# Who copies the projected queries, which banks the last groups use, and where two scale rounds stand

## The diff under test

The eight copies of projected queries all go to ScalarE (VectorE had the last two); the second half of the first group's exponentials stands behind the fourth copy, the first half ahead of it. Pair 6 is projected into another bank, the odd scores of the last group and the outputs trade banks, and the last two score rounds stand together. On VectorE the second group's sums are inverted before the third group's maxima, all maxima come before the first context copy, and the last two normalisations come before the dequantisations. Down scale rounds 2 and 3 stand behind the outputs, in banks of their own in place of a filler matmul, and their dequantisations behind the low-rank input's split; the up projection's banks and order follow. The table that spreads the scales is waited for with the key weights.

```diff
...
 QR_RING, TT_RING = 4, 3
-QP_ACT = 6
 POOL_ADDS = 7
...
         norm1_ready, norm1_ready_dve = sem("norm1_ready"), sem("norm1_ready_dve")
-        qp_full, qp_ready, qp_ready_dve = sem("qp_full"), sem("qp_ready"), sem("qp_ready_dve")
+        qp_full, qp_ready = sem("qp_full"), sem("qp_ready")
         pT_full, pT_ready, pv1_full = sem("pT_full"), sem("pT_ready"), sem("pv1_full")
...
         rope_bank = [bank[6 + n % 2] for n in range(NR)]
-        qp_bank, odd_bank = bank[4], [bank[i] for i in (5, 3, 5, 7, 0)]
-        out1, out1_mean = bank[6][:, 0:D], bank[6][:, D:D + 1]
+        qp_bank = [bank[i] for i in (4, 4, 4, 4, 4, 4, 6, 4)]
+        odd_bank = [bank[i] for i in (5, 3, 5, 7, 6)]
+        out1, out1_mean = bank[5][:, 0:D], bank[5][:, D:D + 1]
...
-        up_bank = [bank[i] for i in (0, 1, 4, 3, 5, 6, 7)]
+        up_bank = [bank[i] for i in (0, 1, 4, 5, 6, 7, 0, 3)]
         y_bank = bank[6:8]
...
         ups_bank = [bank[i] for i in (5, 4, 5, 4)]
-        dns_bank = bank[5]
+        dns_bank = [bank[i] for i in (7, 6, 7, 3)]
         w2s_bank = bank[5]
...
             load_out(4, 8, l_out[1])
-            load(ex_in[EXB:P], expand, l_tables)
+            load(ex_in[EXB:P], expand, l_kr)
             load(wkr_s[:], wkr, l_kr)
...
                 act.wait_ge(qp_full, i + 1)
-                sc.copy(qpT[:, i, :], qp_bank[:, i % 4 * P:(i % 4 + 1) * P]).then_inc(qp_ready, 1)
-            def exp1(g):
+                sc.copy(qpT[:, i, :], qp_bank[i][:, i % 4 * P:(i % 4 + 1) * P]).then_inc(qp_ready, 1)
+            def exp1(g, a=0, b=4):
                 act.wait_ge(nm1_ready, g + 1)
-                for k in range(*SGROUPS[g]):
+                for k in range(*SGROUPS[g])[a:b]:
                     ins = sc.activation(P1[:, k, :], score_of(k), ACT.Exp, bias=nm1[:, k:k + 1], scale=rv[2][:, 4:5], accum_out=rs1[:, k:k + 1])
-                ins.then_inc(exp1_done, 1)
+                if b == 4:
+                    ins.then_inc(exp1_done, 1)
...
+            act.wait_ge(l_kr, 32)
+            sc.copy(ex[EXB:P].rearrange("p k s -> p (k s)"), ex_in[EXB:P]).then_inc(expand_ready, 1)
             queries1(0)
-            act.wait_ge(l_tables, 32)
-            sc.copy(ex[EXB:P].rearrange("p k s -> p (k s)"), ex_in[EXB:P]).then_inc(expand_ready, 1)
             queries1(1)
...
             queries1(7)
+            exp1(0, 0, 2)
             projected1(3)
-            exp1(0)
+            exp1(0, 2, 4)
             projected1(4)
...
             exp1(1)
+            projected1(6)
             probs1(0)
+            projected1(7)
             exp1(2)
...
                 act.wait_ge(up1_full, k + 1)
-                sc.activation(h2T[:, k, :], up_bank[k % UPB][:, 0:P], ACT.Relu).then_inc(h2T_ready, 1)
+                sc.activation(h2T[:, k, :], up_bank[k][:, 0:P], ACT.Relu).then_inc(h2T_ready, 1)
             act.wait_ge(ha_full, 1)
...
                 if n == 0:
-                    dve.wait_ge(l_tables, 32)
+                    dve.wait_ge(l_tables, 16)
                 dve.wait_ge(qb_full, n + 1)
...
                 at = slice(b * 512, (b + 1) * 512)
-                v.scalar_tensor_tensor(WD[:, at], dnq[:, at], -7.5, dns_bank, ALU.add, ALU.mult).then_inc(dn_dequant, 1)
-            def projected1(i):
-                dve.wait_ge(qp_full, i + 1)
-                v.tensor_copy(qpT[:, i, :], qp_bank[:, i % 4 * P:(i % 4 + 1) * P]).then_inc(qp_ready_dve, 1)
+                v.scalar_tensor_tensor(WD[:, at], dnq[:, at], -7.5, dns_bank[b], ALU.add, ALU.mult).then_inc(dn_dequant, 1)
...
             rope_sum(7)
-            projected1(6)
+            over_sums1(1)
             maximum1(2)
-            projected1(7)
-            over_sums1(1)
             maximum1(3)
+            maximum1(4)
             contexts1(0)
-            maximum1(4)
             normalise1(2)
             contexts1(1)
+            normalise1(3)
+            normalise1(4)
             dequant_down(0)
-            normalise1(3)
             dequant_down(1)
-            normalise1(4)
-            dequant_down(2)
-            dequant_down(3)
             dve.wait_ge(o1_full, 1)
...
+            dequant_down(2)
+            dequant_down(3)
             dve.wait_ge(tb_ready, 1)
...
-                pe.wait_ge(l_kr, 16)
+                pe.wait_ge(l_kr, 32)
                 pe.wait_ge(w1s_ready, 2)
...
                     pe.wait_ge(up_dequant, 4)
-                elif n <= QP_ACT:
-                    pe.wait_ge(qp_ready, n)
+                elif n == 6:
+                    pe.wait_ge(qb_taken, 7)
                 else:
-                    pe.wait_ge(qp_ready_dve, n - QP_ACT)
+                    pe.wait_ge(qp_ready, min(n, 6))
                 for hf in range(2):
                     for e in range(2):
-                        ins = mm(qp_bank[64 * e:64 * e + 64, n % 4 * P:(n % 4 + 1) * P], wqrT_s[:, 2 * n + e, hf, :],
+                        ins = mm(qp_bank[n][64 * e:64 * e + 64, n % 4 * P:(n % 4 + 1) * P], wqrT_s[:, 2 * n + e, hf, :],
                                  qr[n % QR_RING][0:HALF, e, hf * P:(hf + 1) * P], hf == 0, hf == 1)
...
                     pe.wait_ge(qb_taken, NR)
-                if n == 7:
-                    pe.wait_ge(cxT_ready[0], 1)
-                pe.wait_ge(qp_ready, min(n + 1, QP_ACT))
-                if n >= QP_ACT:
-                    pe.wait_ge(qp_ready_dve, NR - QP_ACT if n == NR - 1 else n - QP_ACT + 1)
+                pe.wait_ge(qp_ready, n + 1)
                 for e in range(2):
...
                 if g == 0:
-                    pe.wait_ge(qb_taken, NR - 1)
+                    pe.wait_ge(exp1_done, 3)
                     pe.wait_ge(gated, 2)
                 for p in range(SGROUPS[g][0] // 2, SGROUPS[g][1] // 2):
-                    ins = mm(bank[6][:, 0:D + 1], cxT[:, p, :], N2[:, p, :], p == 0, p == HP - 1)
+                    ins = mm(bank[5][:, 0:D + 1], cxT[:, p, :], N2[:, p, :], p == 0, p == HP - 1)
                 if g == NSG - 1:
...
                 if b == 0:
-                    pe.wait_ge(exp1_done, 3)
-                else:
-                    pe.wait_ge(dn_dequant, b)
-                mm(dns_bank, ex[EXB:LUR, 2 + b // 2, :], lu_slots[EXB:LUR, b % 2 * 512:(b % 2 + 1) * 512]).then_inc(dns_full, 1)
+                    pe.wait_ge(exp1_done, 4)
+                if b == 1:
+                    pe.wait_ge(exp1_done, 5)
+                if b == 2:
+                    pe.wait_ge(dn_dequant, 1)
+                if b == 3:
+                    pe.wait_ge(cxT_ready[3], 1)
+                mm(dns_bank[b], ex[EXB:LUR, 2 + b // 2, :], lu_slots[EXB:LUR, b % 2 * 512:(b % 2 + 1) * 512]).then_inc(dns_full, 1)
...
             scores1(6)
+            scores1(7)
             values1(0)
-            scores1(7)
             probs1(1)
...
             values1(1)
+            probs1(2)
             down_scales(0)
-            probs1(2)
             outputs1(1)
-            down_scales(1)
             probs1(3)
             probs1(4)
+            down_scales(1)
             values1(2)
...
             values1(4)
-            down_scales(2)
             outputs1(2)
-            down_scales(3)
             outputs1(3)
             outputs1(4)
-            keep_warm(1, bank[3])
+            down_scales(2)
+            down_scales(3)
...
             def up_main(k):
-                if k >= UPB:
-                    pe.wait_ge(h2T_ready, k - UPB + 1)
+                if k == 5:
+                    pe.wait_ge(dn_dequant, 3)
+                if k == 6:
+                    pe.wait_ge(h2T_ready, 1)
+                if k == 7:
+                    pe.wait_ge(dn_dequant, 4)
                 for c in range(DC):
...
                         pe.wait_ge(xT4_ready, c + 1)
-                    mm(up_bank[k % UPB][:, 0:P], WUv[:, c, k * P:(k + 1) * P], xT4[:, c, :], c == 0, False)
+                    mm(up_bank[k][:, 0:P], WUv[:, c, k * P:(k + 1) * P], xT4[:, c, :], c == 0, False)
             def up_lora(k):
-                mm(up_bank[k % UPB][:, 0:P], lu_slots[0:XAB, k * P:(k + 1) * P], xa_slots[:], False, True).then_inc(up1_full, 1)
+                mm(up_bank[k][:, 0:P], lu_slots[0:XAB, k * P:(k + 1) * P], xa_slots[:], False, True).then_inc(up1_full, 1)
...
             mm(bank[2][XAR:XAR + LRP, 0:P], std3[:], ident).then_inc(xa_full, 1)
-            for k in range(2, UPB - 1):
+            for k in range(2, 5):
                 up_main(k)
...
             pe.wait_ge(xa_ready, 1)
-            up_lora(0)
-            up_lora(1)
-            up_main(UPB - 1)
-            for k in range(2, UPB):
+            for k in range(5):
                 up_lora(k)
-            up_main(HC - 1)
-            up_lora(HC - 1)
+            for k in range(5, HC):
+                up_main(k)
+                up_lora(k)
...
```

## The computation

```python
# second attention: 16 heads, 192 rope channels per query head, 64 latent channels per key
q_hk = (hidden_q @ Wq.T).reshape(Bv, Sv, H, K)
q_big = jnp.einsum('bshk,hkq->bshq', q_hk, w_kc_q)
q_big = _apply_rope(q_big, sin_q[None, :, None, :], cos_q[None, :, None, :])
kv_r = _apply_rope(kv_c, sin_k[None], cos_k[None])
q_r = jnp.einsum('bshq,hqr->bhsr', q_big, W_qr)
k_r = jnp.einsum('bld,hdr->bhlr', kv_r, W_kr)
scores = jnp.einsum('bhsr,bhlr->bhsl', q_r, k_r)
attn = jax.nn.softmax(scores, axis=-1)
ctx_c = jnp.einsum('bhsl,bld->bhsd', attn, kv_r)
ctx_lat = jnp.einsum('bhsd,hkd->bhsk', ctx_c, w_kc_kv)
return ctx_lat.transpose(0, 2, 1, 3).reshape(Bv, Sv, H * K) @ Wo.T
...
# second feed-forward
w_up = ((w_up_q - 7.5) * repeat(w_up_scale, 64)).T      # w_down likewise
x2 = jax.nn.relu(x1 @ w_up + b_up + x1 @ w_up_lora_a @ w_up_lora_b)
y2 = x2 @ w_down + b_down + x2 @ w_down_lora_a @ w_down_lora_b
```

## Where the time went without the edit

| what | value |
|---|---|
| time, median of 3 runs (lowest to highest) | 93.94 us (92.67 to 94.1) |
| the profiled execution's own time | 94.01 us |
| its span, slowest core (all cores) | 92.2 us (89.4 to 92.2) |
| busy share of the span: TensorE, VectorE, ScalarE, GpSimd | 89%, 67%, 48%, 36% |
| TensorE, 55 to 61 us: busy, granted clock | 6.00 of 6.00 us, 1.00 |
| TensorE, 61 to 65 us | 1.93 of 4.00 us, 0.91 |
| TensorE, 65 to 70 us | 5.00 of 5.00 us, 0.50 |
| TensorE, 70 to 73 us | 2.77 of 3.00 us, 0.82 |
| one dequantisation of the down weights on VectorE (128 x 512) | 0.69 us, 4 of them |
| one copy of a projected pair on ScalarE / on VectorE | 0.27 / 0.28 us |

### Profiler output for the unedited kernel

One profiled execution on the slowest core, in us unless ns is written; L12 is line 12 of the kernel. 1 busy time (PEld: TensorE's weight loads), 2 busy tenths in 40 slices (PEclk: granted clock), 3 DMA queues, 4 the chain that ended last, 5 costly groups with the idle time before them and its releaser, 6 DMA issues.

```text
span 92.2 us, 1831 instructions; the slowest of 8 cores (89.4 to 92.2 us)
## 1 busy us (share of the span) xinstructions
PE 81.9 (89%) x657; PEld 58.4 (63%) x657; DVE 61.8 (67%) x164; ACT 44.1 (48%) x129; POOL 33.4 (36%) x70
## 2 busy tenths in 40 slices
PE   4997799989959998999999999957899599899990
PEld 4864455329737654977898887734746265788880
DVE  1389998979889978948855684999527525770011
ACT  5017425899986879531121559196291340206100
POOL 6294700788667003813656256804400000200000
PEclk9999999999999999999999999999555999999999
DMA  1689959999999999999994000000000000000001
GB/s 52 107 183 238 304 185 275 328 276 264 378 369 334 321 261 301 221 277 231 250 304 189 7 0 0 0 7 0 0 0 0 0 0 0 0 0 7 0 4 57
DMA packets 5365, 13.21 MB, mean 143 GB/s; under 512 B 1390, under 2 KB 2478, under 8 KB 4972
## 3 DMA queue, kind: packets, MB, share of 16 engines
q1 hardware_dynamic: 5356, 13.10, 49.7%
HBM read 12.97 MB, written 0.13 MB: 142 GB/s over the span
## 4 chain that ended last, share of the span: by engine, by line
PE 47%; issue 18%; DVE 14%; ACT 13%; POOL 3%; DMA 2%; POOLq 1%; DVEq 0%
PE PB L959 26%; PE PA L959 18%; ACT W1T L530 3%; DMA x<-in_x 2%; ACT arena L517 2%; ACT arena L618 2%; DVE arena L839 1%; DVE mx L855 1%; DVE arena L841 1%; ACT L553 1%; PE PA L967 1%; POOL arena L482 1%; ACT arena L503 1%; ACT arena L558 1%; POOL tb L484 1%
## 5 line engine op out<-in xcount | busy, mean ns | idle before, releaser
L470 POOL TENSOR_TENSOR arena<-arena 96x512 f32<-96x512 f32 x7 | 8.8, 1263 | 9.4 <-DVE arena L841 9.4
L959 PE MATMUL PA<-xT,wq_s 128*128 128x128 f32 x64 | 8.6, 283 | 0.4 <-DVE xT L819 0.4
L959 PE MATMUL PB<-arena,kcq_s 128*96 128x128 f32 x64 | 8.6, 277 | 0.0
L959 PEld LDWEIGHTS PA<-xT,wq_s 128*128 128x128 f32 x64 | 7.6, 191 | 1.3 <-issue 1.0
L370 POOL TENSOR_TENSOR rv<-rv,neghalf 128x1 f32<-128x1 f32 x4 | 2.3, 566 | 17.0 <-DVE rv L686 17.0
L839 DVE TENSOR_TENSOR arena<-PB,rope_s 96x512 f32<-96x512 f32 x8 | 5.5, 686 | 3.7 <-PE PB L959 3.7
L959 PEld LDWEIGHTS PB<-arena,kcq_s 128*96 128x96 f32 x64 | 7.3, 163 | 0.9 <-ACT arena L608 0.4
L608 ACT COPY arena<-PA 128x256 f32<-128x256 f32 x8 | 3.0, 370 | 8.0 <-PE PA L959 8.0
L962 PE MATMUL PA<-cst,arena 128*128 128x128 f32 x38 | 6.6, 315 | 0.0
L959 PE MATMUL PB<-at 128*128 128x256 f32 x12 | 5.3, 636 | 1.2 <-DVE at L710 1.2
L959 PE MATMUL PB<-arena,wqrT_s 96*64 96x128 f32 x64 | 5.3, 285 | 1.1 <-DVE qpT L889 1.1
(11 more groups left out here) (236 smaller groups left out, 196.1 us busy)
## 6 DMA issues: line engine op xcount, KB each, us to landing
wq_s<-in_wq_t SPq DMA_DIRECT2D x4, 512.0 KB, 14.9
kcq_s<-in_kcq SPq DMA_DIRECT2D x4, 384.0 KB, 17.9
wo_s<-in_wo_t SPq DMA_DIRECT2D x2, 512.0 KB, 12.4
wo_s<-in_wo_t SPq DMA_DIRECT2D x1, 1024.0 KB, 9.5
arena<-in_upq_t SPq DMA_DIRECT2D x1, 1024.0 KB, 14.6
arena<-in_dnq_t SPq DMA_DIRECT2D x1, 1024.0 KB, 15.2
arena<-in_w SPq DMA_DIRECT2D x1, 768.0 KB, 6.9
wqrT_s<-in_wqr_t SPq DMA_DIRECT2D x2, 384.0 KB, 20.2
```

The source lines that it names most:

```text
L470: gp.tensor_tensor(qr[n % QR_RING][0:HALF], qr[n % QR_RING][0:HALF], tt[n % TT_RING][0:HALF], ALU.add).then_inc(qr_ready[n], 1)
L959: return nc.tensor.matmul(out_, lhsT, rhs, start=start, stop=stop, skip_group_check=True)
```

## Timing with the edit

Change in run time: -4.7%.

The changed kernel took 88.94 us (median of 4 runs, 88.86 to 89.78), the kernel before 93.93 us in the same comparison: a ratio of 0.953 with a 95% interval of 0.942 to 0.965. The profiled execution took 88.91 us with a span of 87.1 us on its slowest core; outside of the span lie 1.81 us, as before (94.01 less 92.2).

A forecast was written before the change was run, and what follows sets the result against it. TensorE, full until about 61 us, then waits for other engines' queues; four waits set the end. Terms -1 -1.2 -0.8 +0.3 = -2.7 us, plus 1 us from the clock, gave 90.2 us, range 88.5 to 92.2.

The forecast's parts named there:

- The clock: Slowest core at half clock from about 65 to 70 us; shorter gaps expected to give part back, 1 us.
- The early waits: VectorE's 1.32 us before the first sums, TensorE's 1.14 before the last projection, 0.93 at the last scores; together 1 us.
- the last rope: With two first exponentials ahead of the query copy on ScalarE, the last rope comes about 0.8 us sooner.
- Normalising ahead of the dequantisations: Last group's sums no longer wait behind a dequantisation; TensorE's outputs then limit, so 1.2 us of 3.8 us gained.
- The wait of 3.8 us: From the last group's exponentials ending at 69.2 us to its sums inverted at 73.0, behind a dequantisation awaiting scales.
- Scale rounds behind the outputs: Scale round at 76.48 among the output matmuls waits for a dequantisation; behind the outputs it gives back about 0.8 us.
- The late dequantisations: Two dequantisations of 0.69 us move before the last up projections, leaving TensorE fewer to fill its wait; costs 0.3 us.
- The sum at full clock: Early waits, normalising and scale rounds less the late dequantisations' cost: -1 -1.2 -0.8 +0.3 = -2.7 us.
- The turn that the prediction feared: Late dequantisations stall TensorE 1.4 us, clock falls in the last stage, ScalarE's copies eat the early gain: 96 us.

## Looking back

### Why the prediction was right in direction and short in size

The largest single cause of the outcome is TensorE's clock. In the kernel before, TensorE waited twice between 61 and 65 us (busy 1.93 us of 4), and on most cores the granted clock then fell from full (2.4 GHz) to half (1.2 GHz), on the slowest from about 64.4 to 71 us. With unused matmuls put into these two waits and nothing else changed, all cores kept full clock and the kernel took 91.37 us instead of 93.96: 2.59 of the 4.99 us that the change gained. The rest is the shorter schedule, 2.3 us in the spans of cores at full clock (89.4 to 87.1).

The prediction was 90.2 us with a range of 88.5 to 92.2; 88.94 was measured. It had the main causes right, priced the clock too low and the shorter schedule 0.4 us too high; the two misses partly cancelled. Its steps:

- **The clock, counted at 1 us: mis-sized.** The prediction saw the fall, tied it to TensorE's waits, and had the 2.8 us between a core at full clock and the slowest, but it expected only part of that back. All of it came back: eight cores at 1.000, spans within 0.2 us of each other. The waits did not have to vanish. TensorE is still idle for 0.84 us between 61 and 65 us, and the clock holds. The early half of the change alone (query copies, banks of scores and outputs, order of the maxima) already kept it, at 90.31 us; the late half alone (the last normalisations, scale rounds of the down weights, up projections), which leaves TensorE busy for 1.92 us of the 4, did not, and took 92.54 us.
- **The early waits, counted at 1 us: borne out.** These are the waits for the first group's sums, the last projection and the last scores. The kernel with the early half alone takes 1.06 us less than the kernel before with unused matmuls in its waits, both at full clock. The prediction had the last rope 0.8 us sooner. VectorE did win 0.8 us ahead of it (it waits 0.51 us instead of 1.32 for the first sums), but the last rope started only 0.53 us sooner (59.47 against 60.00 us). Of the other 0.27 us, 0.10 went to the rope of the pair before, which now starts only when TensorE has its input ready (56.62 us), and 0.17 to a small VectorE instruction ahead of the last rope, which took 0.85 us instead of 0.68 (told below).
- **Normalising ahead of the dequantisations, counted at 1.2 us: borne out.** At full clock, the stretch from TensorE's product with the values for the second group of heads to that for the third shrank from 4.43 us (66.82 to 71.25) to 3.31 (65.84 to 69.15), 1.12 us. The wait of 3.8 us that the prediction started from was read on a core at half clock; at full clock it was 1.8 us, from the last exponential at 68.4 to the inversion at 70.21.
- **Scale rounds behind the outputs, counted at 0.8 us: borne out in size, not in its reason**, with 0.73 us (3.90 to 3.17 us from the third group's values to VectorE's take-up of the outputs). The prediction named a wait for a dequantisation. With the last two rounds put back among the outputs in banks of their own, so that neither waits for the dequantisation just ahead of it, the stretch was 3.90 us again: the price was the rounds' place, not that wait.
- **The late dequantisations, counted at a cost of 0.3 us: too small.** Moving two dequantisations ahead of the last up projections cost 0.53 us (11.91 to 12.44 us from the take-up to VectorE's last instruction). The timelines show where. Before, on core 1, at full clock again there:

```profile
82.36 0.35 DVE L946 SCALAR_TENSOR_TENSOR xa_slots<-xa_part,sm,xa_rest 102x128 bf16<-102x128 bf16 x1
...
82.99 0.21 PEld L959 LDWEIGHTS PA<-xa_slots,lu_slots 102*128 102x128 bf16 x2
...
84.65 0.16 PEld L959 LDWEIGHTS PA<-arena,ld_a 128*32 128x32 f32 x8 [0.16 <-issue]
```

After, on core 3:

```profile
76.71 0.35 DVE L942 SCALAR_TENSOR_TENSOR xa_slots<-xa_part,sm,xa_rest 102x128 bf16<-102x128 bf16 x1
...
77.18 0.13 PEld L957 LDWEIGHTS PA<-xa_slots,lu_slots 102*128 102x128 bf16 x2 [0.20 <-issue]
...
77.72 0.52 PEld L957 LDWEIGHTS PB<-xT,arena 128*128 128x128 f32 x4 [0.24 <-DVE arena L889]
...
79.53 0.16 PEld L957 LDWEIGHTS PA<-arena,ld_a 128*32 128x32 f32 x8 [0.16 <-issue]
```

  The low-rank products begin 0.47 instead of 0.63 us after VectorE starts the last part of the split, 0.16 us won. But three up projections instead of two now lie behind them, and the first waits 0.24 us for a dequantisation: 2.35 us to the down projection instead of 1.66, 0.69 lost. The net is 0.53. With the two rounds and their dequantisations put back the kernel took 89.36 us, so the move gains 0.42 us by the medians and 0.20 by the traces.

The sum at full clock was 2.7 us and came to 2.3 (0.98 for the early part, read at the second group's values, plus 1.12 plus 0.73 less 0.53). The turn that the prediction feared, a stall of 1.4 us with a fall of the clock in the last stage and ScalarE's added copies eating the early gain, did not come: the clock held, TensorE waited there 0.24 us for a dequantisation, and the last exponential ended at 66.95 us against 68.42 on core 0 of the kernel before.

The wait for the spreading table, which the change also moved, plays no part: the rope that started at 51.61 us before starts at 51.63 after.

### What to carry to other kernels

Read the granted clock of every core before you price a wait of TensorE: here some 2 us of waiting cost most cores a stretch at half clock and the kernel 2.6 us, and a few unused matmuls in the gap both test that and cure it. A core of the same run that kept full clock is a control for pricing the schedule; a wait read on a core at half clock is too long. In an in-order queue, put what feeds the critical engine ahead of work that waits for something else; moving work out of one crowded stretch is worth only what the next stretch does not charge for it, here 0.73 less 0.53 us.

### What the runs showed of the hardware

Equal waits did not end equally. Cores 0 and 1 of the kernel before were both busy for 1.93 us between 61 and 65 us, and only core 1 lost its clock; in the kernel with only the late half of the change cores 6 and 7 were both busy for 1.92 us, and only core 6 lost it. The Trainium skill ("TensorE: Matmul & The Clock Gate", Part 1: The HAM clock gate) says that the clock follows how busy TensorE has lately been, and that the monitor's window "doesn't reset when your kernel starts". By that rule cores with equal waits could differ, which these rows agree with; no run here shows that it is the reason, and it stays open. Which of the two waits matters more was not tried either, but on core 3 of the kernel before the clock fell behind the first alone: TensorE waited there for 1.15 us until 62.22, the clock was at 0.53 between 63 and 64 us with TensorE busy throughout, and the second wait came only behind that.

A small VectorE instruction can be held until GpSimd's ends. The kernel after, core 3, in the timelines of GpSimd and VectorE:

```profile
58.25 1.27 POOL L470 TENSOR_TENSOR arena<-arena 96x512 f32<-96x512 f32 x1
61.74 1.04 POOL L482 TENSOR_TENSOR arena<-arena,rs 128x512 f32<-128x512 f32 x1 [2.22 <-DVE rs L866]
```

```profile
58.70 0.85 DVE L861 TENSOR_SCALAR nm<-mx,rv 128x4 f32<-128x4 f32 x1
62.34 0.47 DVE L861 TENSOR_SCALAR nm<-mx,rv 128x4 f32<-128x4 f32 x1
```

The same two instructions in the kernel before, core 1:

```profile
59.41 0.68 DVE L857 TENSOR_SCALAR nm<-mx,rv 128x4 f32<-128x4 f32 x1
62.95 0.23 DVE L857 TENSOR_SCALAR nm<-mx,rv 128x4 f32<-128x4 f32 x1
```

At 62.95 us GpSimd was idle, and the 128 x 4 instruction took 0.23 us. The one at 59.41 ran beside GpSimd's addition (58.79 to 60.05) and took 0.68. In the kernel after the two end at 59.55 and 62.81, each time 0.03 us after GpSimd's addition or product does (59.52 and 62.78); the one of 0.68 us ends 0.04 us after it (60.09). So the change did not bring this about, but it made it longer. Not every VectorE instruction is held: two maxima (128 x 256) took 0.74 us beside GpSimd's work (from 57.93 us, kernel after) and 0.74 us with GpSimd idle (from 62.18, kernel before). The Trainium skill ("SBUF — State Buffer", SBUF: two separate sides) says that VectorE, for some kinds of its instructions, and GpSimd share a pair of ports, which the one that starts first locks for its whole instruction while the other waits; the trace agrees in the ends, and no run here took GpSimd's work away alone to show it. Such time counts as busy on VectorE, so it is found by comparing one instruction's lengths, not by looking for idle time.
